# Recommender kernel: layers 2 and 3 regrouped over the tiles, small matmuls moved into the head, layer 3 moved behind the first-layer matmuls

## The chip, the cores and the metric

The kernel runs on one core of a Trainium2 chip. The metric is the device time in microseconds (us) of one execution; each kernel is run several times and the median counts. TensorE is called PE below (its weight loads PEld), ScalarE is ACT, VectorE is DVE, GpSimd is POOL, SyncE is SP.

## The reference

For 2048 pairs of a user and an item, two embedding rows of 256 numbers are gathered and joined to x0 (512 numbers). A small cross network and a three-layer network share them:

```python
x0 = jnp.concatenate([user_emb[user], item_emb[item]], axis=-1)
x1 = x0 * (x0 @ cw1)[:, None] + x0
x2 = x0 * (x1 @ cw2)[:, None] + x1
h = relu(x0 @ dW1 + db1)      # 512 -> 256
h = relu(h @ dW2 + db2)       # 256 -> 128
h = relu(h @ dW3 + db3)       # 128 -> 64
out = jnp.concatenate([x2, h], axis=-1) @ Wo + bo
```

All is float32. The kernel rewrites the cross part so that it needs only three dot products of x0 (with cw1, cw2 and the first 512 rows of Wo), which ride along as extra columns of the first layer.

## The kernel before, in words

The 2048 rows are cut into 16 tiles of 128 (t = 0 to 15). Each tile goes through these steps:

- POOL gathers its user and item rows (two indirect DMAs, line 181) into `x[:, t]`, which ACT has filled beforehand (`fill`, line 208).
- PE transposes the four 128x128 blocks (`transpose_tile`, line 438) into one PSUM bank (`tp`, two banks in turn). ACT copies the bank to `xT_hi`, rounded to the fast float format (`hi_of`, line 212), and DVE subtracts to get the rest, `xT_lo` (`lo_of`, line 289).
- Layer 1 is eight matmuls with `xT_hi` as the stationary operand (`layer1_hi`, lines 463 and 464: against the rounded weights and their rest), and four with `xT_lo` (`layer1_lo`, line 469). The first weight load of `layer1_hi(t)` waits for `hi_of(t)`, those of `layer1_lo(t)` for `lo_of(t)`. ACT copies the result to `h1` (`keep_h1`, line 221).
- PE transposes the two halves of `h1` (`transpose_h1`, line 480) into `hT_bank`.

Layers 2 and 3 work on pairs of tiles, (0, 1) to (14, 15), p = 0 to 7. DVE takes the relu and splits it (`split_h1`, lines 334 and 338: two instructions each). `layer2` is six matmuls of 256 columns (lines 491, 492, 495), ACT applies bias and relu (`keep_h2`, line 229), `layer3` is two matmuls (line 506), and DVE adds b3 (line 346) and takes the weighted sum (line 353). The last pair is not split: its tiles go one at a time through plain float32 matmuls (`transpose_h1_last`, `layer2_last`, `layer3_last`; lines 517, 530, 537), and tile 15's b3 is put into its bank ahead of the matmul (`spread_b3_last`, line 521).

Tiles 0 and 1 are handled in halves in the head (`transpose_early`, `early_layer1_hi`, `early_layer1_lo`). There, too, PE turns the bias rows to columns (`biases_to_columns`, line 408), spreads b3, the last rows of Wo and bo over the partitions (`spread_tail_row`, line 399) and computes what b1 adds to layer 2 (`fold_b1`, line 415). `keep_warm` (line 541) issues matmuls on constant data.

The order on each engine is written out by hand, and each engine works strictly through its own list. Semaphores alone connect them. For PE the list is at lines 543 to 590, for ACT at 231 to 264, for DVE at 311 to 384. From p = 1 on, PE's loop runs: transpose `h1` of tile 2p-2, `layer3(p-2)`, half of `layer1_hi(2p)`, transpose `h1` of tile 2p-1, the other half, `transpose_tile(2p+1)`, `layer1_lo(2p)`, `layer2(p-1)`, `layer1_hi(2p+1)`, `transpose_tile(2p+2)`, `layer1_lo(2p+1)`.

Of the kernel before, what the change touches and what calls it, by code (L numbers as in the profile page):

```python
# [11 lines left out]
P = 128  # L12


def recommender(nc, user_ids, item_ids, user_emb, item_emb, cw1, cw2,
# [11 lines left out]
    PAIRS = TILES // S  # L27
# [4 lines left out]
    LAST = PAIRS - 1  # L32
# [8 lines left out]
    with ExitStack() as ctx:  # L41
# [46 lines left out]
        h1_last = sb("h1_last", [P, S, C2, P])  # L88
        h2 = sb("h2", [P, 2, N])
        z3 = sb("z3", [P, PAIRS, S, H3])  # L90
        y3 = sb("y3", [P, PAIRS, S, H3])
# [15 lines left out]
        hT_last = [[hT_bank[:, 0:P], hT_bank[:, P:2 * P]], [h1p[0][:, 0:P], tp[1][:, 0:P]]]  # L107
        h2_last = [h2_bank[:, 0:P], tp[0][:, 0:P]]
        h3_last = [hT_bank[:, 0:H3], spare_bank[:, 0:H3]]
# [20 lines left out]
        h1_hi_ready, h1_lo_ready, h1_last_ready = sem("h1_hi_ready"), sem("h1_lo_ready"), sem("h1_last_ready")  # L130
# [66 lines left out]
        def _(act):  # L197
# [25 lines left out]
            def keep_h2(p):  # L223
                act.wait_ge(h2_done, p + 1)
                if p == 0:
                    act.wait_ge(b2_ready, 1)
                if p >= 2:
                    act.wait_ge(h3_done, p - 1)
                nc.scalar.activation(h2[:, p % 2, :], h2p, ACT.Relu, bias=b2_folded[:, 0:1]).then_inc(h2_ready, 1)
# [10 lines left out]
            early_hi_of(0, 1)  # L240
            fill(3)
            early_hi_of(1, 0)
            keep_h1(0)
            early_hi_of(1, 1)
            fill(4)
            act.wait_ge(w2_landed, 16)
            nc.scalar.activation(w2_hi[:, :, :], w2[:, :, :], ACT.Copy).then_inc(w2_hi_ready, 1)
            fill(5)
            for p in range(1, PAIRS):
                hi_of(2 * p)  # L250
                keep_h1(2 * p - 1)
                fill(2 * p + 4)
                hi_of(2 * p + 1)
                keep_h1(2 * p)
                fill(2 * p + 5)
                keep_h2(p - 1)
            act.wait_ge(h1_done, TILES)
            for cols in (slice(0, P), slice(P, W)):
                nc.scalar.activation(h1[:, TILES - 1, cols], h1p[(TILES - 1) % 2][:, cols], ACT.Copy).then_inc(h1_last_kept, 1)  # L259
            for s in range(S):  # L260
                act.wait_ge(h2_last_done, s + 1)
                act.wait_ge(h3_done, LAST - 1)
                nc.scalar.activation(h2[:, LAST % 2, s * P:(s + 1) * P], h2_last[s], ACT.Relu,
                                     bias=b2_folded[:, 0:1]).then_inc(h2_last_ready, 1)

        @block.vector
        def _(dve):
# [24 lines left out]
            def early_lo_of(t, table):  # L292
# [22 lines left out]
                                           ALU.mult, ALU.add).then_inc(merged, 1)  # L315
            early_lo_of(0, 0)
            early_lo_of(0, 1)
            early_lo_of(1, 0)
            dve.wait_ge(biasT_done, 1)
            nc.vector.tensor_copy(bias[:, :], biasp).then_inc(bias_ready, 1)  # L320
            dve.wait_ge(tail_spread, 1)
            nc.vector.tensor_copy(tail_rows[:, :], tailp).then_inc(tail_kept, 1)
            dve.wait_ge(bias_ready, 1)
            nc.vector.tensor_scalar(neg_b1[:, :], bias[:, 0:C2], -1.0, None, ALU.mult).then_inc(neg_b1_ready, 1)
            early_lo_of(1, 1)
            dve.wait_ge(w2_hi_ready, 1)
            nc.vector.tensor_tensor(w2_lo[:, :, :], w2[:, :, :], w2_hi[:, :, :].bitcast(f32), ALU.subtract).then_inc(w2_lo_ready, 1)

            def split_h1(p):
                dve.wait_ge(hT_done, S * p + S)  # L330
                if p >= 2:
                    dve.wait_ge(h2_done, p - 1)
                for n in range(C2):
                    nc.vector.tensor_scalar(h1_hi[:, p % 2, n, :], hTp[:, n * N:(n + 1) * N], neg_b1[:, n:n + 1], None,  # L334
                                            ALU.max).then_inc(h1_hi_ready, 1)
                for n in range(C2):
                    dve.wait_ge(h1_hi_ready, C2 * p + n + 1)
                    nc.vector.scalar_tensor_tensor(h1_lo[:, p % 2, n, :], hTp[:, n * N:(n + 1) * N], neg_b1[:, n:n + 1],  # L338
                                                   h1_hi[:, p % 2, n, :].bitcast(f32),
                                                   ALU.max, ALU.subtract).then_inc(h1_lo_ready, 1)  # L340

            def add_b3(p):
                dve.wait_ge(h3_done, p + 1)
                if p == 0:
                    dve.wait_ge(tail_kept, 1)
                nc.vector.tensor_tensor(z3[:, p, :, :], h3p.rearrange("p (s n) -> p s n", s=S),
                                        b3_rows.rearrange("p (a n) -> p a n", a=1).to_broadcast([P, S, H3]),
                                        ALU.add).then_inc(z3_ready, 1)

            def deep_scores(p):  # L350
                dve.wait_ge(z3_ready, p + 1)
                for s in range(S):
                    nc.vector.scalar_tensor_tensor(y3[:, p, s, :], z3[:, p, s, :], 0.0, woh_rows, ALU.max, ALU.mult,
                                                   accum_out=deep[:, p * S + s:p * S + s + 1]).then_inc(deep_ready, 1)

            for p in range(1, PAIRS):
                lo_of(2 * p)
                if p == 1:
                    dve.wait_ge(fold_done, 1)
                    nc.vector.tensor_tensor(b2_folded[:, :], foldp, bias[:, C2:C2 + 1], ALU.add).then_inc(b2_ready, 1)  # L360
                    dve.wait_ge(neg_b1_ready, 1)
                split_h1(p - 1)
                lo_of(2 * p + 1)
                if p >= 2:
                    add_b3(p - 2)
                    deep_scores(p - 2)
            for s in range(S):
                for n in range(C2):
                    dve.wait_ge(hT_last_done, C2 if s == 0 else C2 + n + 1)
                    nc.vector.tensor_scalar(h1_last[:, s, n, :], hT_last[s][n], neg_b1[:, n:n + 1], None,  # L370
                                            ALU.max).then_inc(h1_last_ready, 1)
            add_b3(LAST - 1)
            deep_scores(LAST - 1)

            dve.wait_ge(h3_last_done, 1)
            nc.vector.tensor_tensor(z3[:, LAST, 0, :], h3_last[0], b3_rows, ALU.add).then_inc(z3_ready, 1)
            dve.wait_ge(z3_ready, PAIRS)
            for s, z in enumerate((z3[:, LAST, 0, :], h3_last[1])):
                dve.wait_ge(h3_last_done, s + 1)
                nc.vector.scalar_tensor_tensor(y3[:, LAST, s, :], z, 0.0, woh_rows, ALU.max, ALU.mult,  # L380
                                               accum_out=deep[:, LAST * S + s:LAST * S + s + 1]).then_inc(deep_ready, 1)
# [5 lines left out]
        def _(pe):  # L387
# [84 lines left out]
            def transpose_h1(t):  # L472
                p, s = t // S, t % S
                pe.wait_ge(h1_kept, t + 1)
                if s == 0 and p == 0:
                    pe.wait_ge(early_lo_ready, 3)
                elif s == 0:
                    pe.wait_ge(h1_lo_ready, C2 * p)
                for n in range(C2):
                    last = nc.tensor.transpose(hTp[:, n * N + s * P:n * N + (s + 1) * P], h1[:, t, n * P:(n + 1) * P], ident[:, :])  # L480
                last.then_inc(hT_done, 1)

            def layer2(p):
                if p == 0:
                    pe.wait_ge(w2_lo_ready, 1)
                    pe.wait_ge(bias_ready, 1)
                else:
                    pe.wait_ge(h2_ready, p)
                for c in range(C2):
                    pe.wait_ge(h1_hi_ready, C2 * p + c + 1)  # L490
                    mm(h2p, w2_hi[:, c, :], h1_hi[:, p % 2, c, :], start=(c == 0), stop=False)  # L491
                    mm(h2p, w2_lo[:, c, :], h1_hi[:, p % 2, c, :], start=False, stop=False)  # L492
                for c in range(C2):
                    pe.wait_ge(h1_lo_ready, C2 * p + c + 1)
                    last = mm(h2p, w2_hi[:, c, :], h1_lo[:, p % 2, c, :], start=False, stop=(c == C2 - 1))  # L495
                last.then_inc(h2_done, 1)

            def layer3(p):
                if p == 0:
                    pe.wait_ge(w3_landed, 16)  # L500
                    pe.wait_ge(tail_kept, 1)
                else:
                    pe.wait_ge(z3_ready, p)
                pe.wait_ge(h2_ready, p + 1)
                for s in range(S):
                    last = mm(h3p[:, s * H3:(s + 1) * H3], h2[:, p % 2, s * P:(s + 1) * P], w3[:, :], start=True, stop=True)  # L506
                last.then_inc(h3_done, 1)

            def transpose_h1_last(s):
                for n in range(C2):  # L510
                    if s == 0 and n == 0:
                        pe.wait_ge(h1_kept, TILES - 1)
                        pe.wait_ge(h1_lo_ready, C2 * LAST)
# [98 lines left out]
```

## Time and profile before

| what | value |
|---|---|
| time, median of 3 runs (lowest, highest) | 58.65 us (58.49, 59.15) |
| time of the profiled execution | 58.86 us |
| its span (first to last instruction) | 57.0 us |
| PE busy | 51.8 us (91%) |
| PE weight loads busy | 48.4 us (85%) |
| DVE, ACT, POOL busy | 33.7, 29.2, 34.9 us |
| granted PE clock, mean | 0.992 |

The time holds 1.86 us that lie around the span. Engines run side by side, so busy times do not add up; the engine whose work follows without gaps is the one to look at. Matmuls overlap: one of them takes about 0.28 us from start to end, while the next one ends 0.12 us later. It is therefore the ends, or the starts of the weight loads, that show how fast PE gets on, and not the durations.

### The profile page before, as it was taken

The page shows a single profiled execution, that of the slowest core. Times are in us where ns is not written, and L with a number is a line of the kernel's source. Part 1 is how long each engine was busy: PE and PEld are TensorE (multiplying, and loading weights), DVE is VectorE, ACT ScalarE, POOL GpSimd, SP SyncE. Part 2 cuts the span into 40 slices and gives each one's busy share as a digit, 9 for nine tenths or more (in the row PEclk, how much of TensorE's full clock was granted, in tenths as well). Part 3 has the DMA queues.
Part 4 walks back from the last instruction along what each step waited for, and adds up shares of the span by engine and source line. Part 5 has one row for each costly group of instructions (what it writes and reads, how often), then busy time and mean ns, then how long its engine had stood idle before and what let it go on. Part 6 is the DMA issues. An engine that isn't in the chain of part 4 may idle for free.

```text
span 57.0 us, 1169 instructions
## 1 busy us (share of the span) xinstructions
PE 51.8 (91%) x404; PEld 48.4 (85%) x404; DVE 33.7 (59%) x113; ACT 29.2 (51%) x65; POOL 34.9 (61%) x43
## 2 busy tenths in 40 slices
PE   1999479979999999999999999999999999999930
PEld 1784258869999999999999999999999999899720
DVE  4356863632694269546934891599169736944760
ACT  0099826569556627490938193648506360543500
POOL 6167777776777777777776777777777600001600
PEclk9999999999999999999999999999999999999996
DMA  0175304000000010000000000000000000000000
GB/s 0 16 233 175 62 15 128 20 15 16 8 15 10 15 26 13 11 13 20 10 10 13 19 10 16 11 17 16 17 11 10 16 12 11 0 0 0 0 0 6
DMA packets 2974, 1.45 MB, mean 25 GB/s; under 512 B 1747, under 2 KB 2846, under 8 KB 2969
## 3 DMA queue, kind: packets, MB, share of 16 engines
q0 software_dynamic: 1536, 0.66, 5.7%
q10 hardware_dynamic: 690, 0.53, 3.1%
q1 hardware_dynamic: 742, 0.19, 1.4%
q8 instruction: 3, 0.05, 0.4%
q14 instruction: 3, 0.02, 0.1%
HBM read 4.91 MB, written 0.01 MB: 86 GB/s over the span
## 4 chain that ended last, share of the span: by engine, by line
PE 80%; DMA 8%; issue 4%; DVE 2%; ACT 1%; POOL 0%; DVEq 0%
PE h1p L463 13%; PE h1p L469 12%; PE h1p L464 12%; PE tp L438 11%; PE hT_bank L480 5%; PE h_bank L506 5%; DMA x<-L_rec_item_emb,row_ids 5%; PE h_bank L495 3%; DMA ids<-r_user 3%; PE h_bank L492 3%; PE h_bank L491 3%; PE h1p L449 3%; PE h1p L450 2%; PE h1p L455 1%; PE h_bank L530 1%
## 5 line engine op out<-in xcount | busy, mean ns | idle before, releaser
L181 POOL DMA_INDIRECT x<-L_rec_item_emb,row_ids x16 | 16.4, 1028 | 4.9 <-issue 4.9
L181 POOL DMA_INDIRECT x<-L_rec_user_emb,row_ids x15 | 15.0, 998 | 4.6 <-issue 4.6
L212 ACT ACTIVATE xT_hi<-tp 128x512 fp32r<-128x512 f32 x14 | 8.4, 598 | 15.8 <-PE tp L438 15.8
L463 PE MATMUL h1p<-w_hi,xT_hi 128*128 128x260 f32 x56 | 15.5, 304 | 0.0
L289 DVE TENSOR_TENSOR xT_lo<-tp,xT_hi 128x512 fp32r<-128x512 f32 x14 | 9.6, 685 | 9.1 <-ACT xT_hi L212 9.1
L464 PE MATMUL h1p<-w_lo,xT_hi 128*128 128x260 f32 x56 | 14.4, 283 | 0.0
L464 PEld LDWEIGHTS h1p<-w_lo,xT_hi 128*128 128x128 f32 x56 | 10.6, 190 | 0.0
L463 PEld LDWEIGHTS h1p<-w_hi,xT_hi 128*128 128x128 f32 x56 | 10.6, 189 | 0.0
L469 PE MATMUL h1p<-w_hi,xT_lo 128*128 128x260 f32 x56 | 10.1, 302 | 0.0
L208 ACT ACTIVATE x<-end_rows 128x512 f32<-128x512 f32 x14 | 8.8, 627 | 0.0
L438 PE MATMUL tp<-ident,x 128*128 128x128 f32 x56 | 8.4, 272 | 0.0
L334 DVE TENSOR_SCALAR h_hi<-hT_bank,neg_b 128x256 fp32r<-128x256 f32 x14 | 6.1, 479 | 3.5 <-PE hT_bank L480 3.5
L469 PEld LDWEIGHTS h1p<-w_hi,xT_lo 128*128 128x128 f32 x56 | 7.6, 189 | 0.1
L438 PEld LDWEIGHTS tp<-ident,x 128*128 128x128 f32 x56 | 6.5, 140 | 0.0
L338 DVE SCALAR_TENSOR_TENSOR h_lo<-hT_bank,neg_b,h_hi 128x256 fp32r<-128x256 f32 x14 | 6.1, 474 | 0.0
L221 ACT ACTIVATE h<-h1p 128x260 f32<-128x260 f32 x15 | 5.7, 383 | 0.5 <-PE h1p L469 0.4
L480 PE MATMUL hT_bank<-ident,h 128*128 128x128 f32 x28 | 5.3, 272 | 0.0
L541 PE MATMUL h_bank<-dense 128*128 128x256 bf16 x20 | 3.6, 338 | 1.2 <-DVE dense L268 1.2
L187 POOL TENSOR_SCALAR plus<-h 128x32 f32<-128x32 f32 x1 | 0.3, 306 | 7.1 <-ACT h L259 7.1
L506 PE MATMUL h_bank<-w,h 128*128 128x64 f32 x28 | 3.9, 262 | 0.0
L506 PEld LDWEIGHTS h_bank<-w,h 128*128 128x128 f32 x28 | 3.7, 191 | 0.0
L541 PEld LDWEIGHTS h_bank<-dense 128*128 128x128 bf16 x20 | 2.2, 118 | 1.7 <-DVE dense L268 1.2
(105 smaller groups left out, 75.4 us busy)
## 6 DMA issues: line engine op xcount, KB each, us to landing
w<-L_rec_dW ACTq DMA_DIRECT2D x2, 256.0 KB, 3.1
x<-L_rec_user_emb,row_ids POOLq DMA_INDIRECT x16, 2.5
x<-L_rec_item_emb,row_ids POOLq DMA_INDIRECT x16, 2.4
w<-L_rec_dW SPq DMA_DIRECT2D x1, 128.0 KB, 2.1
vec_rows<-L_rec_cw SPq DMA_DIRECT2D x2, 2.0 KB
w<-L_rec_dW SPq DMA_DIRECT2D x1, 32.0 KB, 1.9
ids<-r_item ACTq DMA_DIRECT2D x1, 8.0 KB, 1.9
ids<-r_user SPq DMA_DIRECT2D x1, 8.0 KB, 1.8
```

Source lines behind the costliest of these rows:

```text
L181: pool.indirect_dma_start(out=x[:, t, table, :], out_offset=None, in_=TABLES[table], in_offset=bass.IndirectOffsetOnAxis(ap=row_ids[:, tab ...
L208: nc.scalar.activation(x[:, t, :, :], end_rows[:, :, :], ACT.Copy).then_inc(filled, 1)
L212: nc.scalar.activation(xT_hi[:, t, :, :], tp[t % 2][:, :], ACT.Copy).then_inc(hi_ready, 1)
L289: nc.vector.tensor_tensor(xT_lo[:, t, :, :], tp[t % 2][:, :].rearrange("p (c n) -> p c n", c=C1), xT_hi[:, t, :, :].bitcast(f32), ALU.subt ...
L334: nc.vector.tensor_scalar(h1_hi[:, p % 2, n, :], hTp[:, n * N:(n + 1) * N], neg_b1[:, n:n + 1], None, ALU.max).then_inc(h1_hi_ready, 1)
L338: nc.vector.scalar_tensor_tensor(h1_lo[:, p % 2, n, :], hTp[:, n * N:(n + 1) * N], neg_b1[:, n:n + 1], h1_hi[:, p % 2, n, :].bitcast(f32), ...
L438: last = nc.tensor.transpose(tp[t % 2][:, wc * P:(wc + 1) * P], x[:, t, table, c * P:(c + 1) * P], ident[:, :])
L463: mm(h1p[t % 2][:, 0:W], xT_hi[:, t, c, :], w1_hi[:, c, :], start=(c == 0), stop=False)
L464: mm(h1p[t % 2][:, 0:W], xT_hi[:, t, c, :], w1_lo[:, c, :], start=False, stop=False)
L469: last = mm(h1p[t % 2][:, 0:W], xT_lo[:, t, c, :], w1_hi[:, c, :], start=False, stop=(c == C1 - 1))
L480: last = nc.tensor.transpose(hTp[:, n * N + s * P:n * N + (s + 1) * P], h1[:, t, n * P:(n + 1) * P], ident[:, :])
L506: last = mm(h3p[:, s * H3:(s + 1) * H3], h2[:, p % 2, s * P:(s + 1) * P], w3[:, :], start=True, stop=True)
```

## The change

- The groups of layers 2 and 3 become: tile 0 alone, the pairs (1, 2) to (13, 14), tile 15 alone (group q = 0 to 8). The pairs are split into two parts as before; the two single tiles use plain float32 matmuls.
- In the head, `biases_to_columns` and `spread_tail_row` move to between the two early transposes of tile 0, in place of one `keep_warm` matmul. `transpose_early(1, 0)` moves ahead of `early_layer1_hi(0, 1)`. The transposes of tile 0's `h1`, `fold_b1` and layer 2 of tile 0 come ahead of `transpose_tile(2)`. The rows of b3 are put into `spare_bank` for two tiles (13 and 14) right after it.
- In the loop, `layer3(q-1)` stands behind all of `layer1_hi(2q+1)` and ahead of `transpose_tile(2q+2)`. `layer3(6)` stands ahead of `transpose_tile(15)`.
- At the end, `layer2` of the pair (13, 14) is cut in two parts with the transposes of tile 15's `h1` between them; then follow layer 2 of tile 15 and both layers 3. Tile 15's b3 is added by DVE, and those of 13 and 14 are in the bank already.
- ACT and DVE lists follow. ACT has `keep_h2(0)` ahead of `hi_of(2)`.

The core of the diff:

```diff
@@ ACT @@
             early_hi_of(0, 1)
+            early_hi_of(1, 0)
             fill(3)
-            early_hi_of(1, 0)
             keep_h1(0)
             early_hi_of(1, 1)
-            fill(4)
...
+            fill(4)
+            keep_h1(1)
+            keep_h2(0)
+            hi_of(2)
             fill(5)
-            for p in range(1, PAIRS):
...
+            fill(6)
+            for q in range(1, PAIRS):
+                hi_of(2 * q + 1)
+                keep_h1(2 * q)
+                fill(2 * q + 5)
+                hi_of(2 * q + 2)
+                keep_h1(2 * q + 1)
+                fill(2 * q + 6)
+                keep_h2(q)
+            hi_of(LAST)
+            keep_h1(LAST - 1)
@@ DVE @@
+            lo_of(2)
+            dve.wait_ge(tail_kept, 1)
+            for q in range(1, PAIRS):
+                lo_of(2 * q + 1)
+                split_h1(q)
+                lo_of(2 * q + 2)
+                add_b3(q - 1)
+                deep_scores(q - 1)
+            add_b3(PAIRS - 1)
+            deep_scores(PAIRS - 1)
+            lo_of(LAST)
+            split_h1(PAIRS)
+            relu_alone(1, hT_last, hT_last_done, (1, 2))
...
+            nc.vector.tensor_tensor(z3[:, LAST, :], h3_last, b3_rows, ALU.add).then_inc(z3_ready, 1)
+            dve.wait_ge(z3_ready, PAIRS + 1)
+            deep_score(LAST, z3[:, LAST, :])
@@ PE @@
+            def layer2_alone(i, out, done):
+                for c in range(C2):
+                    pe.wait_ge(h1_alone_ready, C2 * i + c + 1)
+                    last = mm(out, w2[:, c, :], h1_alone[:, i, c, :], start=(c == 0), stop=(c == C2 - 1))
+                last.then_inc(done, 1)
...
+            def spread_b3_last():
+                pe.wait_ge(early_lo_ready, 2 * EARLY)
                 for s in range(S):
...
+                    mm(h3_pair_last[:, s * H3:(s + 1) * H3], ones[0:1, :], b3_row, start=(s == 0), stop=False, skip_group_check=True)
...
             transpose_early(0, 0)
-            keep_warm(1)
+            biases_to_columns()
+            spread_tail_row()
             transpose_early(0, 1)
             early_layer1_hi(0, 0)
+            transpose_early(1, 0)
             early_layer1_hi(0, 1)
-            transpose_early(1, 0)
             early_layer1_lo(0, 0)
             early_layer1_lo(0, 1)
-            biases_to_columns()
-            spread_tail_row()
             early_layer1_hi(1, 0)
             transpose_early(1, 1)
             early_layer1_lo(1, 0)
+            transpose_h1(0)
+            fold_b1()
             early_layer1_hi(1, 1)
+            early_layer1_lo(1, 1)
+            pe.wait_ge(bias_ready, 1)
+            layer2_alone(0, h2p[:, 0:P], h2_done)
             transpose_tile(2)
-            early_layer1_lo(1, 1)
...
+            spread_b3_last()
+            layer1_hi(2, range(C1))
+            transpose_tile(3)
+            layer1_lo(2)
+            for q in range(1, PAIRS):
+                transpose_h1(2 * q - 1)
+                layer1_hi(2 * q + 1, range(CH))
+                transpose_h1(2 * q)
+                layer1_hi(2 * q + 1, range(CH, C1))
+                layer3(q - 1)
+                transpose_tile(2 * q + 2)
+                layer1_lo(2 * q + 1)
+                layer2_hi(q)
+                layer2_lo(q)
+                layer1_hi(2 * q + 2, range(C1))
+                if q == PAIRS - 1:
+                    layer3(q)
+                transpose_tile(2 * q + 3)
+                layer1_lo(2 * q + 2)
+            transpose_h1(LAST - 2)
+            layer1_hi(LAST, range(CH))
+            transpose_h1(LAST - 1)
+            layer1_hi(LAST, range(CH, C1))
+            layer1_lo(LAST)
+            layer2_hi(PAIRS)
+            transpose_h1_last()
+            layer2_lo(PAIRS)
+            pe.wait_ge(lo_ready, TILES - EARLY - 1)
+            layer2_alone(1, h2_last_p, h2_last_done)
+            layer3_pair_last()
+            layer3_last()
```

In the new numbering PAIRS is 7, LAST is tile 15, `transpose_tile` is line 458, `layer1_lo` line 489, `transpose_h1` line 503, `layer1_hi` lines 483 and 484, `layer3` line 535, `layer2_hi` lines 518 and 519.

What stands on PE between the transposes of an x tile and the first matmul that needs their copy, in the loop of the kernel before (`tp` is the bank of the x transposes, `h1p` that of layer 1, `hT_bank` that of the `h1` transposes, `h_bank` with `w,h` that of layer 3):

```order
L438 MATMUL tp<-ident,x 128x128 x4
L469 MATMUL h1p<-w_hi,xT_lo 128x260 x4
L480 MATMUL hT_bank<-ident,h 128x128 x2
L506 MATMUL h_bank<-w,h 128x64 x2
L463 MATMUL h1p<-w_hi,xT_hi 128x260
```

And in the changed kernel, up to the next tile's transposes:

```order
L458 MATMUL tp<-ident,x 128x128 x4
L489 MATMUL h1p<-w_hi,xT_lo 128x260 x4
L503 MATMUL hT_bank<-ident,h 128x128 x2
L483 MATMUL h1p<-w_hi,xT_hi 128x260
...
L503 MATMUL hT_bank<-ident,h 128x128 x2
...
L535 MATMUL h_bank<-w,h 128x64 x2
L458 MATMUL tp<-ident,x 128x128 x4
```

The two matmuls of layer 3 have left the place between the transposes of tile 2q+1 and its first layer-1 matmul; they stand behind that tile's eight `xT_hi` matmuls.

PE at the end of the kernel before, from tile 15's last layer-1 matmuls on (`h_last` is the relu of a tile that goes alone):

```order
L469 MATMUL h1p<-w_hi,xT_lo 128x260 x4
L517 MATMUL hT_bank<-ident,h 128x128 x2
L506 MATMUL h_bank<-w,h 128x64 x2
L517 MATMUL h1p<-ident,h 128x128
L517 MATMUL tp<-ident,h 128x128
L530 MATMUL h_bank<-h_last,w 128x128 x2
L530 MATMUL tp<-h_last,w 128x128 x2
L537 MATMUL hT_bank<-w,h 128x64
L537 MATMUL spare_bank<-w,h 128x64
```

The same place in the changed kernel (`h_alone` is now the relu of tile 15, `h_hi` and `h_lo` are those of the pair 13, 14):

```order
L489 MATMUL h1p<-w_hi,xT_lo 128x260 x4
L518 MATMUL h_bank<-h_hi,w_hi 128x256
L519 MATMUL h_bank<-h_hi,w_lo 128x256
...
L555 MATMUL h1p<-ident,h 128x128
L555 MATMUL tp<-ident,h 128x128
L524 MATMUL h_bank<-h_lo,w_hi 128x256 x2
L509 MATMUL tp<-h_alone,w 128x128 x2
L546 MATMUL spare_bank<-w,h 128x64 x2
L560 MATMUL hT_bank<-w,h_last 128x64
```

Layer 2 of a split pair now stands behind tile 15's first layer, where an unsplit pair stood; the transposes of tile 14 and one `layer3` of an earlier pair have moved ahead of it.

## Rows read from the trace of the kernel before

**Rows 1.** The page, its first line.

```profile
span 57.0 us, 1169 instructions
```

**Rows 2.** Busy time by stretch: stretch, length, busy (instructions) per engine, granted PE clock, DMA.

```profile
20.00:30.00 10.00, 10.00 (x87) 10.00 (x87) 6.66 (x22) 5.53 (x13) 7.65 (x8) 1.00 0.07 15
...
53.00:57.00 4.00, 1.60 (x11) 1.19 (x9) 1.65 (x12) 0.73 (x2) 0.75 (x3) 0.89 0.02 2
```

**Rows 3.** The chain that ended last, in order: start us, us, engine, tile, line.

```profile
9.83 0.22 PE hT_bank L426 x2
10.05 0.48 PE h1p L455 x4
...
13.18 0.44 PE tp L438 x4
...
14.08 0.34 PE h_bank L415 x4
...
16.26 0.49 PE h1p L469 x4
...
19.42 0.22 PE hT_bank L480 x2
19.64 0.39 PE h_bank L506 x4
...
20.33 0.12 PE h1p L463
...
46.35 0.22 PE hT_bank L480 x2
...
52.70 0.57 PE h_bank L530 x4
```

**Rows 4.** Timeline around 46 us: start us, us, engine, line, what; idle time before it.

```profile
45.27 0.60 PE L438 MATMUL tp<-ident,x 128*128 128x128 f32 x4
...
45.91 0.60 ACT L212 ACTIVATE xT_hi<-tp 128x512 fp32r<-128x512 f32 x1 [0.92 <-PE tp L438]
46.09 0.25 PEld L480 LDWEIGHTS hT_bank<-ident,h 128*128 128x128 f32 x2
46.30 0.52 PEld L506 LDWEIGHTS h_bank<-w,h 128*128 128x128 f32 x4
...
46.75 0.19 PEld L463 LDWEIGHTS h1p<-w_hi,xT_hi 128*128 128x128 f32 x1
```

**Rows 5.** Timeline around 14 us, tile 2's copy and first layer-1 matmul.

```profile
13.66 0.60 ACT L212 ACTIVATE xT_hi<-tp 128x512 fp32r<-128x512 f32 x1
...
14.37 0.19 PEld L463 LDWEIGHTS h1p<-w_hi,xT_hi 128*128 128x128 f32 x1
14.40 0.36 PE L463 MATMUL h1p<-w_hi,xT_hi 128*128 128x260 f32 x1
```

**Rows 6.** Timeline on POOL: the gather of tile 1's user rows.

```profile
6.42 1.00 POOL L181 DMA_INDIRECT x<-L_rec_user_emb,row_ids  x1 [0.30 <-issue]
```

**Rows 7.** Line 181 in that stretch: from a gather's start to its landing.

```profile
DMA to landing us min/median/max: 2.5/2.5/2.5
```

**Rows 8.** Timeline of the end.

```profile
48.55 0.87 DVE L338 SCALAR_TENSOR_TENSOR h_lo<-hT_bank,neg_b,h_hi 128x256 fp32r<-128x256 f32 x2
...
52.88 0.34 DVE L370 TENSOR_SCALAR h_last<-tp,neg_b 128x128 f32<-128x128 f32 x1
...
53.11 0.68 PE L530 MATMUL tp<-h_last,w 128*128 128x128 f32 x4
...
53.83 0.37 ACT L263 ACTIVATE h<-tp,b_folded 128x128 f32<-128x128 f32 x1
54.20 0.22 DVE L376 TENSOR_TENSOR z<-hT_bank,tail_rows 128x64 f32<-128x64 f32 x1 [0.38 <-PE hT_bank L537]
...
54.25 0.43 PE L537 MATMUL spare_bank<-w,h 128*128 128x64 f32 x2
...
54.98 0.17 DVE L384 TENSOR_TENSOR score<-base,deep 128x16 f32<-128x16 f32 x1
```

More of the change, by code:

```diff
@@ L26, in recommender @@
     N = S * P
-    PAIRS = TILES // S
+    PAIRS = TILES // S - 1
     CH = HALF // P
@@ L221, in keep_h1, with keep_h2 @@
                 nc.scalar.activation(h1[:, t, :], h1p[t % 2][:, 0:W], ACT.Copy).then_inc(h1_kept, 1)
-            def keep_h2(p):
-                act.wait_ge(h2_done, p + 1)
-                if p == 0:
+            def keep_h2(q):
+                rows = P if q == 0 else N
+                act.wait_ge(h2_done, q + 1)
+                if q == 0:
                     act.wait_ge(b2_ready, 1)
-                if p >= 2:
-                    act.wait_ge(h3_done, p - 1)
-                nc.scalar.activation(h2[:, p % 2, :], h2p, ACT.Relu, bias=b2_folded[:, 0:1]).then_inc(h2_ready, 1)
+                if q >= 2:
+                    act.wait_ge(h3_done, q - 1)
+                nc.scalar.activation(h2[:, q % 2, 0:rows], h2p[:, 0:rows], ACT.Relu, bias=b2_folded[:, 0:1]).then_inc(h2_ready, 1)
             for table in range(2):
@@ L240, in _ @@
             early_hi_of(0, 1)
+            early_hi_of(1, 0)
             fill(3)
-            early_hi_of(1, 0)
             keep_h1(0)
             early_hi_of(1, 1)
-            fill(4)
             act.wait_ge(w2_landed, 16)
             nc.scalar.activation(w2_hi[:, :, :], w2[:, :, :], ACT.Copy).then_inc(w2_hi_ready, 1)
+            fill(4)
+            keep_h1(1)
+            keep_h2(0)
+            hi_of(2)
             fill(5)
-            for p in range(1, PAIRS):
[L250 to L256, printed above, removed]
+            fill(6)
[9 more added lines that the diff above has]
+            keep_h1(LAST - 1)
             act.wait_ge(h1_done, TILES)
             for cols in (slice(0, P), slice(P, W)):
[L259 to L264, printed above, removed]
+                nc.scalar.activation(h1[:, LAST, cols], h1p[LAST % 2][:, cols], ACT.Copy).then_inc(h1_last_kept, 1)
+            keep_h2(PAIRS)
+            act.wait_ge(h2_last_done, 1)
+            nc.scalar.activation(h2_last[:, :], h2_last_p, ACT.Relu, bias=b2_folded[:, 0:1]).then_inc(h2_last_ready, 1)
         @block.vector
@@ L315, in _, with relu_alone @@
                                            ALU.mult, ALU.add).then_inc(merged, 1)
+            def relu_alone(i, parts, done, counts):
+                for n in range(C2):
+                    dve.wait_ge(done, counts[n])
+                    nc.vector.tensor_scalar(h1_alone[:, i, n, :], parts[n], neg_b1[:, n:n + 1], None,
+                                            ALU.max).then_inc(h1_alone_ready, 1)
             early_lo_of(0, 0)
-            early_lo_of(0, 1)
-            early_lo_of(1, 0)
@@ L325, in _, with split_h1 @@
             early_lo_of(1, 1)
+            dve.wait_ge(neg_b1_ready, 1)
+            relu_alone(0, [hTp[:, n * N:n * N + P] for n in range(C2)], hT_done, (1, 1))
+            dve.wait_ge(fold_done, 1)
+            nc.vector.tensor_tensor(b2_folded[:, :], foldp, bias[:, C2:C2 + 1], ALU.add).then_inc(b2_ready, 1)
             dve.wait_ge(w2_hi_ready, 1)
             nc.vector.tensor_tensor(w2_lo[:, :, :], w2[:, :, :], w2_hi[:, :, :].bitcast(f32), ALU.subtract).then_inc(w2_lo_ready, 1)
[L329 to L332, printed above, removed]
+            def split_h1(q):
+                dve.wait_ge(hT_done, S * q + 1)
+                if q >= 3:
+                    dve.wait_ge(h2_done, q - 1)
@@ L350, in deep_scores @@
[L350 to L366, printed above, removed]
@@ L377, in _, with tiles_of, add_b3 @@
[L377 to L381, printed above, removed]
+            def tiles_of(q):
+                return range(0, 1) if q == 0 else range(2 * q - 1, 2 * q + 1)
+            def add_b3(q):
+                tiles = tiles_of(q)
+                dve.wait_ge(h3_done, q + 1)
+                nc.vector.tensor_tensor(z3[:, tiles[0]:tiles[-1] + 1, :],
+                                        h3p[:, 0:len(tiles) * H3].rearrange("p (s n) -> p s n", n=H3),
+                                        b3_rows.rearrange("p (a n) -> p a n", a=1).to_broadcast([P, len(tiles), H3]),
+                                        ALU.add).then_inc(z3_ready, 1)
@@ L479, in transpose_h1 @@
+                col = 0 if t == 0 else s * P
                 for n in range(C2):
-                    last = nc.tensor.transpose(hTp[:, n * N + s * P:n * N + (s + 1) * P], h1[:, t, n * P:(n + 1) * P], ident[:, :])
+                    last = nc.tensor.transpose(hTp[:, n * N + col:n * N + col + P], h1[:, t, n * P:(n + 1) * P], ident[:, :])
                 last.then_inc(hT_done, 1)
-            def layer2(p):
-                if p == 0:
-                    pe.wait_ge(w2_lo_ready, 1)
-                    pe.wait_ge(bias_ready, 1)
-                else:
[L488 to L496, printed above, removed]
@@ new lines, in layer2_hi, with layer2_lo @@
+            def layer2_hi(q):
+                if q == 1:
+                    pe.wait_ge(w2_lo_ready, 1)
+                pe.wait_ge(h2_ready, q)
+                for c in range(C2):
+                    pe.wait_ge(h1_hi_ready, C2 * (q - 1) + c + 1)
+                    mm(h2p, w2_hi[:, c, :], h1_hi[:, q % 2, c, :], start=(c == 0), stop=False)
+                    mm(h2p, w2_lo[:, c, :], h1_hi[:, q % 2, c, :], start=False, stop=False)
+            def layer2_lo(q):
+                for c in range(C2):
+                    pe.wait_ge(h1_lo_ready, C2 * (q - 1) + c + 1)
+                    last = mm(h2p, w2_hi[:, c, :], h1_lo[:, q % 2, c, :], start=False, stop=(c == C2 - 1))
+                last.then_inc(h2_done, 1)
@@ new lines, in layer3 @@
+            def layer3(q):
+                if q == 0:
+                    pe.wait_ge(w3_landed, 16)
+                    pe.wait_ge(b2_ready, 1)
+                else:
+                    pe.wait_ge(z3_ready, q)
+                pe.wait_ge(h2_ready, q + 1)
+                for s in range(1 if q == 0 else S):
+                    last = mm(h3p[:, s * H3:(s + 1) * H3], h2[:, q % 2, s * P:(s + 1) * P], w3[:, :], start=True, stop=True)
+                last.then_inc(h3_done, 1)
+            def spread_b3_last():
+                pe.wait_ge(early_lo_ready, 2 * EARLY)
+                for s in range(S):
+                    mm(h3_pair_last[:, s * H3:(s + 1) * H3], ones[0:1, :], b3_row, start=(s == 0), stop=False, skip_group_check=True)
@@ L507, in layer3, with layer3_pair_last, transpose_h1_last @@
+            def layer3_pair_last():
+                pe.wait_ge(h2_ready, PAIRS + 1)
+                for s in range(S):
+                    last = mm(h3_pair_last[:, s * H3:(s + 1) * H3], h2[:, PAIRS % 2, s * P:(s + 1) * P], w3[:, :],
+                              start=False, stop=(s == S - 1), skip_group_check=True)
                 last.then_inc(h3_done, 1)
-            def transpose_h1_last(s):
+            def transpose_h1_last():
+                pe.wait_ge(h1_kept, TILES - 1)
+                pe.wait_ge(lo_ready, TILES - EARLY)
@@ L520, in spread_b3_last @@
-            def spread_b3_last():
-                mm(h3_last[1], ones[0:1, :], b3_row, start=True, stop=False)
-            def layer2_last(s):
-                if s == 0:
-                    pe.wait_ge(h2_ready, LAST)
-                else:
-                    pe.wait_ge(lo_ready, TILES - EARLY - 1)
-                for c in range(C2):
-                    pe.wait_ge(h1_last_ready, C2 * s + c + 1)
-                    last = mm(h2_last[s], w2[:, c, :], h1_last[:, s, c, :], start=(c == 0), stop=(c == C2 - 1))
-                last.then_inc(h2_last_done, 1)
```

116 lines of the change are left out of this document (39 added, 77 removed).

## The prediction

> **What bounds the kernel now.** I read the first line of the page, then the busy time by stretch, then the chain that ended last, then the timeline at the places that the change touches. The span is 57.0 us of a 58.86 us execution [rows 1]. The reader is to see in the stretch 20 to 30 us that PE and its weight loads are both busy for all of 10.00 us, at the full clock of 2.4 GHz, while DVE, ACT and POOL have over two tenths of the time free; only the end, 53 to 57, has PE idle for more than half [rows 2]. The chain then shows how even this is: the transposes of the even tile's `h1` come at 19.42 and again, five pairs later, at 46.35 [rows 3]. That is 26.93 / 5 = 5.39 us a pair. Its content is 24 layer-1 matmuls at 0.12, eight x transposes (two times 0.44), four `h1` transposes (two times 0.22), six of layer 2 at 0.12 and layer 3 at 0.39: 2.88 + 0.88 + 0.44 + 0.72 + 0.39 = 5.31 us. So PE bounds the middle with hardly a gap, and a change can gain in the head and at the end only, where PE waits. It can lose anywhere.
>
> The amount of PE work is nearly the same before and after: 16 tiles through layer 3, seven split pairs and two single tiles through layer 2. Only one more b3 matmul comes in, and one constant matmul goes.
>
> **The middle.** PE transposes an x tile, ACT copies it, and the first weight load of `layer1_hi` needs the copy. In the trace the transposes that start at 45.27 end at 45.87, ACT starts at 45.91 and needs 0.60, to 46.51 [rows 4]. How long the weight load takes to notice is shown once, at tile 2, where PE did have to wait: the copy ends at 13.66 + 0.60 = 14.26, the weight load starts at 14.37 (0.11 later) and its matmul ends at 14.40 + 0.36 = 14.76 [rows 5]. So from the end of the x transposes to the earliest possible weight load there are 0.04 + 0.60 + 0.11 = 0.75 us, and to that matmul's end 1.14 us. At 46 us the load could have started at 46.62, and did so at 46.75 [rows 4]: what covered the wait was `layer1_lo` (0.48), two `h1` transposes (0.22) and layer 3 (0.39).
>
> The change takes layer 3 out of this cover. The weight loads of the `h1` transposes start at 46.09 and the next one follows at 46.30 [rows 4]. In the new order this next one is that of `layer1_hi`, and it can't start before 46.62. That is a stall of 0.32 us. By the ends it is the same: cover 0.48 + 0.22 + 0.12 = 0.82 against 1.14. What is late behind it is everything, since PE works in order and has no spare time in the pair; the next x transposes come later by as much, and the next copy too, so nothing is caught up. ACT is not to blame (it sat idle for 0.92 us before this copy [rows 4]) and cannot start earlier. The place exists for each odd tile from 3 to 15: 7 x 0.32 = **+2.24 us**. The even tiles are safe: layer 2, 0.72 us, is in their cover. Behind the moved layer 3 I see no cost: it needs `keep_h2(q-1)`, which ACT has issued right behind the layer 2 of the pair before, over a us earlier.
>
> From above I bound a stall by 0.37 (the 5.39 of the trace against the sum of 5.31 may hold a small wait that stays where it is), from below by 0.08: the array itself is done with the `h1` transposes at 46.57, by the chain (46.35 + 0.22), and if it could take up the late weights at once, only 46.62 + 0.03 - 46.57 would be lost. I take 0.32, because in rows 5 a late first load is followed by its matmul's end 0.39 later, and not by a shorter one.
>
> The Trainium skill ("TensorE: Matmul & The Clock Gate", Step-by-step: what each phase is for) has it that PE pulls weight loads ahead of matmuls in flight, so that they hide behind them. Taken alone, this would let the lead of the weight loads swallow the stall; that is the lower bound of 0.08 above. The row of tile 2 speaks against it, since a load that waits for a semaphore has nothing to be pulled ahead with.
>
> **The head.** I follow PE to the end of tile 2's last layer-1 matmuls, which is 16.26 + 0.49 = 16.75 before [rows 3]. After the change: the early transposes of tile 1's first half stand ahead of tile 0's second half and need the gather that starts at 6.42 and lands 2.5 us later, at 8.92 [rows 6, 7]. With 0.11 us to notice, 0.39 from a late load to its matmul's end [rows 5] and 0.11 for the second, they end at 9.5 (before at 9.83 + 0.22 = 10.05 [rows 3]). Moved into the gap while PE waits for tile 0's item rows, the bias and tail-row matmuls cost nothing; without that gap they would cost about 0.5. Then, with the prices of rows 3: four matmuls and four (0.48 each) to 10.48; four of tile 1 to 10.96; two transposes 0.22, two matmuls 0.24, two `h1` transposes 0.22, the fold 0.34 to 11.98. Tile 1's second half needs its copy first (an estimate of 0.38, between half and all of the 0.60 of rows 4): its first matmul ends at 11.18 + 0.04 + 0.38 + 0.50 = 12.10, the fourth at 12.46; two more to 12.70; layer 2 of tile 0 with 0.57 to 13.27; the transposes of tile 2 (0.44) to 13.71. Now comes the same wait as in the middle, bare: 1.14 to 14.85, and only the b3 matmuls stand beside it, which is why I cost them at nothing (0.4 to 0.7 us without that cover). Seven more matmuls at 0.12 to 15.69, tile 3's transposes to 16.13, four matmuls to 16.6. So this point comes **0.15 us earlier**, with layer 2 of tile 0 and b3 done in addition, and one pair of `h1` transposes not yet done.
>
> **From there to the end.** Six passes of the loop at 5.39 = 32.34, plus layer 3 of pair 6 (0.39) less half of the first layer 3 (one tile, 0.20): 32.53, to the end of `layer1_lo(14)`. Then, without the stall: `h1` transposes of 13 (0.22), four matmuls (0.48), those of 14 (0.22): 0.92. From here DVE sets the pace: it starts 0.04 later and needs 0.88 (two of line 334, at the price of 338) and 0.87 for the pair's split [rows 8], to 2.71, then two relus of tile 15, of which the second ends about 0.64 later, 3.35. PE's own work to this point is shorter (0.48 + 0.48 for tile 15's layer 1, 0.48 for the pair's layer 2, then the transposes). The rest goes by the steps of before: the relu that ends at 53.22 was followed by layer 2's end at 53.79 (0.57), ACT's copy to 54.20 (0.41), layer 3's end at 54.68 (0.48), and the last addition's end at 55.15 (0.47) [rows 8]. New is tile 15's b3 addition ahead of its sum, 0.26. Sum: 3.35 + 0.57 + 0.41 + 0.48 + 0.26 + 0.47 = 5.54. This tail I bound by 0.4 on either side.
>
> The end without stalls: 16.6 + 32.53 + 5.54 = 54.67, against 55.15 before: **-0.48**. With stalls: -0.48 + 2.24 = **+1.76 us**. Made against the profiled execution this is 58.86 + 1.76 = 60.6; that execution lay 0.21 over the median of the runs shown, so the median goes from 58.65 to **60.4 us**.
>
> **The rivals.**
> 1. *The cover holds* (the side of not slower). Place: the first weight load of tiles 3, 5 to 15. If the pulled-ahead loads leave only 0.08 of each stall, the sum is -0.48 + 0.56 = +0.1: 58.7; if nothing is left of it, 58.2. For it speaks that the weight load due at 46.30 would stand 0.27 us ahead of the end of the transposes before it, 46.57; against it, rows 5. It decides from 0.15 us a tile: below that the whole stays within 1% (0.59 us), and below 0.07 the change is no loss.
> 2. *Faster.* No stalls, and the head gains more: tile 3's rows are there early enough for its transposes to end 0.3 us sooner if ACT's copy of tile 2 isn't late behind `keep_h2(0)`. Then -0.48 - 0.3 = -0.8: 57.9.
> 3. *The clock.* It is granted in full through the middle, and falls only in the stretch 53 to 57 with PE idle for 2.4 of 4 us [rows 2]. If seven short stalls or the constant matmul taken out of the head let it fall to 1.2 GHz for the length of one pair, that pair takes twice 5.39 us: 60.4 + 5.4 = 65.8. Against it: where it did fall, PE was idle for over half of the stretch.
>
> **How the numbers follow.** Forecast with stalls of about 0.3: 0.70. Rival 1: 0.17. Rival 2: 0.09. Rival 3: 0.04. About what a measurement of this kernel tells from no change is 1%. Slower by over 1% are the forecast and rival 3, 0.74; within 1% is rival 1, 0.17; faster is rival 2, 0.09. Around the forecast, stalls of 0.25 to 0.37 and the tail's 0.4 give 59.8 to 61.0; for 8 in 10 the range must take in most of rival 1, so it runs from 58.3 to 61.0.
>
> **What would show it.** In the changed trace: each odd tile's first weight load of line 483 has idle time of about 0.3 us before it and starts 0.11 us after ACT's copy ends; a pair takes 5.7 us and not 5.39; tile 2's last layer-1 matmuls end near 16.6; from `layer1_lo(14)`'s end to the last addition there are some 5.9 us, stall included, with DVE's split ahead of PE's last steps. Wrong would be a pair of 5.4 us: then the lead of the weight loads covers the copy. Wrong in the head would be transposes of tile 1 that are released well after 9.0.

## The result, and the profile after

The changed kernel took 59.84 us (median of 4 runs, 59.62 to 60.67) beside 58.57 us of the kernel before in the same comparison: 1.27 us more. The ratio, 1.019 with a 95% interval of 1.0108 to 1.0272, is taken without the slow execution of 60.67 us, which is the profiled one, and stands for 1.1 us. On another occasion it took 59.83 us beside 58.62, ratio 1.0223 (1.0164 to 1.0283). So it is slower by 1.1 to 1.3 us.

The first profile of the changed kernel has a span of 58.9 us and one event that held PE up: a gather that lands 3.8 us after its start, where 2.5 us is usual. It is the item half of tile 5. First the weight load that waits for it in the timeline, then what line 185 says of the gather that starts at 17.93:

```profile
21.77 0.20 PEld L458 LDWEIGHTS tp<-ident,x 128*128 128x128 f32 x2 [0.82 <-DMA x<-L_rec_item_emb,row_ids]
```

```profile
DMA to landing us min/median/max: 3.8/3.8/3.8
```

A second profile of the same kernel (called `after_again`) is free of it, with a span of 57.9 us, and is used from here on. Its busy time by stretch, the same two stretches as in [rows 2]:

```profile
20.00:30.00 10.00, 9.84 (x83) 9.42 (x83) 6.15 (x20) 5.07 (x13) 7.56 (x9) 1.00 0.06 12
53.00:57.00 4.00, 2.16 (x14) 1.72 (x14) 1.81 (x11) 0.84 (x2) 1.09 (x4) 1.00 0.01 1
```

The weight loads now have 0.58 us of 10 free, where they had none, and 83 matmuls fit in where 87 did; the clock is full in both. PE's matmul row, at 9.84, nearly hides this: read the weight loads. What they waited for stands in the list of waits (who waited for whom: total us, times, longest):

```profile
PEld h1p L483 <- issue: 2.3, 8, 0.3
```

Eight waits, 0.3 us each: tile 2's and those of the seven odd tiles. The timeline shows one, tile 13's, and answers to [rows 4]:

```profile
43.16 0.60 PE L458 MATMUL tp<-ident,x 128*128 128x128 f32 x4
...
43.80 0.60 ACT L216 ACTIVATE xT_hi<-tp 128x512 fp32r<-128x512 f32 x1 [0.92 <-PE tp L458]
43.98 0.24 PEld L503 LDWEIGHTS hT_bank<-ident,h 128*128 128x128 f32 x2
...
44.51 0.19 PEld L483 LDWEIGHTS h1p<-w_hi,xT_hi 128*128 128x128 f32 x1 [0.29 <-issue]
44.54 0.36 PE L483 MATMUL h1p<-w_hi,xT_hi 128*128 128x260 f32 x1
```

The x transposes end at 43.76, ACT copies from 43.80 to 44.40, and the weight load starts 0.11 us later. Nothing is issued between the `h1` transposes' loads and this one, because layer 3 is no longer there. "issue" as the releaser means that the view found no instruction that ended just then; by the timeline it is ACT's copy, 0.11 us before.

The chain of that profile gives the pace, as [rows 3] does for before (start, us, what):

```profile
15.89 0.47 PE h1p L489 x4
...
20.83 0.43 PE tp L458 x4
...
26.45 0.44 PE tp L458 x4
...
43.33 0.44 PE tp L458 x4
...
44.24 0.22 PE hT_bank L503 x2
44.54 0.36 PE h1p L483
...
49.77 0.48 PE h1p L489 x4
```

From 20.83 to 43.33 are four pairs: 5.62 us a pair, against 5.39. Tile 13's first layer-1 matmul ends at 44.90, which is 0.44 after the end of the `h1` transposes (44.46) where a step is 0.12: the stall is 0.32 us by the ends. Tile 2's last layer-1 matmuls end at 16.36 (15.89 + 0.47), against 16.75 before. From the end of `layer1_lo(14)`, 50.25, to the last addition's end are 5.81 us; the timeline of that end answers to [rows 8]:

```profile
52.32 0.87 DVE L357 SCALAR_TENSOR_TENSOR h_lo<-hT_bank,neg_b,h_hi 128x256 fp32r<-128x256 f32 x2
...
53.52 0.34 DVE L328 TENSOR_SCALAR h_alone<-tp,neg_b 128x128 f32<-128x128 f32 x1
...
53.73 0.52 PEld L509 LDWEIGHTS tp<-h_alone,w 128*128 128x128 f32 x4 [0.30 <-issue]
...
54.48 0.37 ACT L273 ACTIVATE h_last<-tp,b_folded 128x128 f32<-128x128 f32 x1 [0.34 <-PE tp L509]
...
55.37 0.22 DVE L399 TENSOR_TENSOR z<-hT_bank,tail_rows 128x64 f32<-128x64 f32 x1
...
55.89 0.17 DVE L404 TENSOR_TENSOR score<-base,deep 128x16 f32<-128x16 f32 x1
```

PE's loads for tile 15's layer 2 sit idle for 0.30 us until DVE, busy with the pair's split, gets to tile 15's relus.

### The profile page after: what moved, and what is told of

The parts are those of the page before. It is cut to its first block, busy times and chain, and to the rows that moved or that the text cites. A ratio compares the mean times of both kernels' runs of the same rounds, so it can differ in the third digit from the quotient of the medians.

```text
span 58.9 us, 1168 instructions
## 1 busy us (share of the span) xinstructions
PE 52.6 (89%) x405; PEld 48.0 (82%) x405; DVE 34.2 (58%) x113; ACT 29.4 (50%) x65; POOL 34.6 (59%) x43
## 4 chain that ended last, share of the span: by engine, by line
PE 62%; POOL 16%; issue 7%; DMA 6%; ACT 3%; DVE 1%
POOL x L185 16%; PE h1p L483 11%; PE h1p L489 10%; PE h1p L484 9%; PE tp L458 8%; DMA x<-L_rec_item_emb,row_ids 6%; PE hT_bank L503 4%; PE h_bank L535 4%; PE h_bank L564 4%; PE h_bank L524 3%; PE h_bank L518 2%; PE h_bank L519 2%; PE spare_bank L415 1%; ACT x L240 1%; ACT end_rows L238 1%
## 5 line engine op out<-in xcount | busy, mean ns | idle before, releaser
L234 ACT ACTIVATE h<-h_bank,b_folded 128x256 f32<-128x256 f32 (+1 forms) x8 | 3.7, 461 | 1.4 <-PE h_bank L524 1.3
L503 PEld LDWEIGHTS hT_bank<-ident,h 128*128 128x128 f32 x30 | 3.7, 140 | 0.0
```

The source lines that it names most:

```text
L503: last = nc.tensor.transpose(hTp[:, n * N + col:n * N + col + P], h1[:, t, n * P:(n + 1) * P], ident[:, :])
```

## The experiments

Times are compared with runs of the kernel before on the same chip.

### Layer 3 back into the cover

`e1_l3_between`:

```diff
                 transpose_h1(2 * q - 1)
+                layer3(q - 1)
                 layer1_hi(2 * q + 1, range(CH))
                 transpose_h1(2 * q)
                 layer1_hi(2 * q + 1, range(CH, C1))
-                layer3(q - 1)
```

> The changed kernel with layer3(q-1) put back between the transposes of h1 and layer1_hi(2q+1), all else as changed. Cover theory (layer 3 used to hide ACT's copy): the idle time before the first weight load of line 483 goes from 0.29 us to nothing for tiles 3 to 13 and stays at tile 15; a pair takes 5.39 us instead of 5.62, so 6 x 0.23 = 1.4 us less than the changed kernel, about 58.4 us. Rival (the loss is in the new head and tail, the gaps are covered anyway): within 0.3 us of the changed kernel, about 59.6.

Measured: 58.46 us beside 58.73, ratio 0.9948 (0.9913 to 0.9983). The list of waits has two entries left, tile 2 and tile 15:

```profile
PEld h1p L483 <- issue: 0.6, 2, 0.3
```

and the chain shows the pair back at its old length (two pairs from 28.99 to 39.76, 5.385 each). It also shows the step of the first layer-1 matmul behind layer 3, 0.18 us where the others take 0.12:

```profile
27.36 0.39 PE h_bank L535 x4
27.76 0.18 PE h1p L483
...
28.99 0.44 PE tp L458 x4
...
39.76 0.44 PE tp L458 x4
```

One moved call takes back 1.4 us of the changed kernel's time and puts it a little under the kernel before. The rival that the head and the tail cost the time falls.

### Layer 3 ahead of the transposes of `h1`

`e2_l3_first`:

```diff
+                layer3(q - 1)
                 transpose_h1(2 * q - 1)
                 layer1_hi(2 * q + 1, range(CH))
                 transpose_h1(2 * q)
                 layer1_hi(2 * q + 1, range(CH, C1))
-                layer3(q - 1)
```

> The changed kernel with layer3(q-1) ahead of the transposes of h1, so that it is still in the cover but layer1_hi follows the h1 transposes. Cover theory: no idle time for tiles 3 to 13, about 58.4 us or less. If, beside that, layer 3's two matmuls cost 0.06 us more when a first-layer weight load (0.19 us) follows their 64-column matmuls, a pair takes 5.33 us here against 5.39 with layer 3 in between; if not, both take 5.39. Rival (loss in head and tail): about 59.6 us.

Measured: 58.42 us beside 58.73, ratio 0.9962 (0.9923 to 1.0). The chain:

```profile
27.62 0.23 PE hT_bank L503 x2
27.84 0.12 PE h1p L483
...
29.02 0.44 PE tp L458 x4
...
39.67 0.44 PE tp L458 x4
```

That is 5.325 us a pair, 0.06 less than with layer 3 in between, as the second guess had it: the first layer-1 matmul, now behind the `h1` transposes, takes 0.12 us. The times of the two kernels, 58.42 and 58.46, do not tell them apart; only the pace in the profile does.

### The kernel before with the cover taken away

`e3_before_bare`:

```diff
-                if p >= 2:
-                    layer3(p - 2)
                 layer1_hi(2 * p, range(CH))
                 transpose_h1(2 * p - 1)
                 layer1_hi(2 * p, range(CH, C1))
+                if p >= 2:
+                    layer3(p - 2)
```

> The kernel before with nothing changed but layer3(p-2) moved behind all of layer1_hi(2p). Cover theory: idle time of about 0.3 us appears before the first weight load of tiles 4 to 14 (six of them), a pair takes 5.62 us, and the kernel gets 6 x 0.23 = 1.4 us slower than before, about 60.0 us. Rival (loss in head and tail alone): as before, 58.6.

Measured: 60.05 us beside 58.73, ratio 1.0243 (1.0202 to 1.0283). Its list of waits and one of the waits in its timeline:

```profile
PEld h1p L463 <- issue: 1.7, 6, 0.3
```

```profile
41.20 0.60 ACT L212 ACTIVATE xT_hi<-tp 128x512 fp32r<-128x512 f32 x1 [0.83 <-PE tp L438]
...
41.91 0.19 PEld L463 LDWEIGHTS h1p<-w_hi,xT_hi 128*128 128x128 f32 x1 [0.29 <-issue]
```

The move alone, without head, tail or regrouping, costs 1.3 us. It suffices for the whole slowdown.

### Still less cover

`e5_less_cover`:

```diff
-                transpose_h1(2 * q - 1)
                 layer1_hi(2 * q + 1, range(CH))
+                transpose_h1(2 * q - 1)
                 transpose_h1(2 * q)
```

> The changed kernel with one more thing taken out of the cover: transpose_h1(2q-1), 0.22 us, moves behind the first half of layer1_hi(2q+1). Cover theory: the idle time before tile 2q+1's first weight load grows from 0.29 to 0.51 us for tiles 3 to 13, a pair takes 5.84 us, 6 x 0.22 = 1.3 us slower than the changed kernel, about 61.1 us. If the wait were not ACT's copy but something tied to the order (a bank, a mode switch of PE), the time would stay near 59.8.

Measured: 61.18 us beside 58.73, ratio 1.0465 (1.0402 to 1.0528). The wait before tile 9's first weight load in the timeline, and two pairs of the chain:

```profile
34.01 0.19 PEld L483 LDWEIGHTS h1p<-w_hi,xT_hi 128*128 128x128 f32 x1 [0.48 <-issue]
```

```profile
26.99 0.45 PE tp L458 x4
...
38.67 0.45 PE tp L458 x4
```

The pair takes 5.84 us, 0.22 more than the changed kernel's 5.62: the length of the `h1` transposes that left the cover. The idle time grew by 0.19 and not 0.22. A wait whose length follows the cover is no matter of a bank or of PE's modes.

### The changed kernel again, and layer 2 as a cover for tile 2

> The changed kernel once more, for a profile in which no gather lands late. The first profile had one landing 3.8 us after its start where 2.5 is usual, with 0.8 us of PE idle behind it. Without it: span about 58.0 us, the pairs 5.62 us apart, time about 59.8.

Measured: 59.83 us beside 58.62, span 57.9 us, pairs 5.62 us apart, as shown above.

`e4_l2_covers_tile2`:

```diff
             # PE
+            transpose_tile(2)
             layer2_alone(0, h2p[:, 0:P], h2_done)
-            transpose_tile(2)
             spread_b3_last()
             # ACT
+            hi_of(2)
             keep_h2(0)
-            hi_of(2)
```

> The changed kernel with layer 2 of tile 0 behind transpose_tile(2) instead of ahead of it, and keep_h2(0) behind hi_of(2) on ACT. If tile 2's copy is as bare as the loop's, layer 2's 0.45 to 0.57 us then stands beside it: tile 2's first weight load comes 0.3 to 0.45 us earlier, and so does all behind it, about 59.4 us. If the gather of tile 2 or 3 holds PE there (rival), tile 2's or 3's transposes wait for it and at most 0.1 us is gained.

Measured: 59.67 us beside 58.62, ratio 1.019 (1.0116 to 1.0265). The changed kernel in the same comparison had 59.83, so nothing is settled by the times. The timelines show it: tile 2's first weight load with its wait in `after_again`,

```profile
13.40 0.52 PEld L541 LDWEIGHTS spare_bank<-tail_row,ones 1*128 1x128 f32 x4 [0.17 <-issue]
...
14.22 0.19 PEld L483 LDWEIGHTS h1p<-w_hi,xT_hi 128*128 128x128 f32 x1 [0.30 <-issue]
```

and without one in this kernel:

```profile
14.07 0.19 PEld L483 LDWEIGHTS h1p<-w_hi,xT_hi 128*128 128x128 f32 x1
```

The load comes 0.15 us earlier, less than expected. The b3 matmuls already covered part of the copy, so only 0.30 of idle time was there to take. And the head of this profile ran 0.09 late: tile 1's layer 1 ends at 12.68 by the chain, in `after_again` at 12.59. Counted from there, tile 3's transposes come 0.24 us sooner (15.30 against 15.45). Tile 2's transposes had no wait for their gather.

### The small matmuls back in their old place

`e6_rows_late`:

```diff
             # PE
             transpose_early(0, 0)
-            biases_to_columns()
-            spread_tail_row()
+            keep_warm(1)
...
             early_layer1_lo(0, 1)
+            biases_to_columns()
+            spread_tail_row()
```

(DVE's copies of them move behind `early_lo_of(0, 1)`.)

> The changed kernel with the bias and tail-row matmuls back behind tile 0's first layer and the constant matmul back in their old place. If the move hid them in PE's wait for tile 0's item rows, they cost their 0.5 to 0.6 us again, about 60.3 us; if they cost nothing in the old place either (rival: the gathers bound the head), the time stays at 59.8.

Measured: 60.46 us beside 58.62, ratio 1.0303 (1.0261 to 1.0344), so 0.63 us above the changed kernel. In its profile tile 2's transposes start at 13.27, in `after_again` at 12.87. The move into PE's wait for tile 0's rows is worth its 0.4 to 0.6 us here.

`e8_before_rows_early` makes that move in the kernel before, with DVE's copies of them:

```diff
             transpose_early(0, 0)
-            keep_warm(1)
+            biases_to_columns()
+            spread_tail_row()
             transpose_early(0, 1)
...
             early_layer1_lo(0, 1)
-            biases_to_columns()
-            spread_tail_row()
```

> The kernel before with only the bias and tail-row matmuls moved between the early transposes of tile 0 (in place of the constant one), DVE's copies of them following. If the move is worth its 0.4 to 0.6 us by itself: about 58.1 us, and the regrouping of layers 2 and 3 is worth nothing beside it. Rival: tile 2's transposes already start as their gather lands (12.92 in the trace of before), so PE only waits there instead; then the time stays within 0.3 us of before, and it takes tile 0's layer 2 in that place to make use of the move.

Measured: 58.44 us beside 58.67, ratio 0.9957 (0.9933 to 0.998). Only about 0.2 us of the 0.6 arrive. In its timeline, the weight loads of tile 1's two layer-1 halves wait for ACT's copies, and tile 2's transposes for their gather:

```profile
10.31 0.19 PEld L449 LDWEIGHTS h1p<-w_hi,xT_hi 128*128 128x128 f32 x1 [0.27 <-issue]
...
11.81 0.19 PEld L449 LDWEIGHTS h1p<-w_hi,xT_hi 128*128 128x128 f32 x1 [0.50 <-issue]
...
12.76 0.20 PEld L438 LDWEIGHTS tp<-ident,x 128*128 128x128 f32 x2 [0.21 <-DMA x<-L_rec_item_emb,row_ids]
```

The wait of 0.50 us is not new: the kernel before has it too, at 12.43. New are those of 0.27 and 0.21 us. From the first weight load of tile 0's item half to the end of tile 2's transposes are 13.20 - 8.81 = 4.39 us here and 13.62 - 9.07 = 4.55 before, so 0.16 us are gained. PE came earlier and found nothing ready. In the changed kernel, tile 0's `h1` transposes, the fold and its layer 2 stand behind tile 1's first half, and the move is worth more there.

### Everything covered

`e9_before_both` is `e8_before_rows_early` with `layer3(p - 2)` ahead of `transpose_h1(2 * p - 2)`.

> The same, and layer3(p-2) ahead of the transposes of h1 instead of behind them. If a first-layer weight load behind layer 3's short matmuls costs 0.05 us (the pair took 5.38 with that order and 5.33 without), six pairs give 0.3 us more: a pair of 5.33 us and a time about 0.3 us under the kernel without this second edit. If the 0.05 was tied to the new grouping, the pair stays at 5.39.

Measured: 58.19 us beside 58.67, ratio 0.9935 (0.99 to 0.9971). Its chain has the pair at 5.335 us, so the 0.05 does not hang on the grouping:

```profile
28.74 0.44 PE tp L438 x4
...
39.41 0.44 PE tp L438 x4
```

`e7_all_covered` is the changed kernel with the edits of `e2_l3_first` and `e4_l2_covers_tile2`, and with `layer3(6)` moved from ahead of `transpose_tile(15)` to behind `layer1_lo(14)`, where it covers tile 15's copy (DVE's sums for it move behind `relu_alone(1, ...)`).

> The changed kernel with layer3(q-1) ahead of the h1 transposes, layer3(6) moved to cover tile 15's copy, and layer 2 of tile 0 covering tile 2's. Cover theory: all seven stalls gone (7 x 0.3, of which 0.23 to 0.3 counts) and 0.3 to 0.45 at tile 2: about 57.6 us, which is faster than both. Rival (the gathers come 2.6 us a tile and PE now catches up with them): idle time moves to the waits for the gathers in the first tiles, and the time stays near 58.2.

Measured: 58.01 us beside 58.62, ratio 0.9871 (0.98 to 0.9941). Its profile had a late gather again at tile 5, 0.67 us of PE's time, so it was run once more:

> The changed kernel with all seven copies covered and tile 2's too, once more beside the two others, for a profile without a late gather: span about 55.9 us, pairs 5.33 us apart, no idle time before any first weight load of line 483, time about 57.7 us.

Measured: 57.90 us beside 58.67, ratio 0.9883 (0.9821 to 0.9945), span 56.1 us. Its list of waits has no line for line 483 at all. This is the fastest kernel of the study, 1.2% under the kernel before and 1.9 us under the changed one. The times are 0.4 and 0.2 us above the 57.6 and 57.7 us expected.

## Why the prediction came out as it did

It said slower, 60.4 us, +1.76; measured were +1.27 and +1.21, inside the range of 58.3 to 61.0. The direction and the main mechanism were right; the size was half a microsecond too large, and one effect of the move was missed. By its steps:

- **The stall.** Its place, its seven tiles and its working (0.04 + 0.60 + 0.11 us from the transposes to the weight load) are as forecast. The size was 0.32 a tile, and by the ends that is what tile 13 shows; the idle time of the weight loads is 0.29. The 0.11 us was not shown only once before, as the prediction has it: a weight load of tile 1 at 12.43 in the trace of before, with 0.50 us of idle time ahead of it, starts 0.12 us after its copy's end at 12.31. That the weight loads' lead does not swallow it, as rival 1 had it, is shown by the experiments that take cover away and give it back. The Trainium skill's rule of pulled-ahead weight loads ("TensorE: Matmul & The Clock Gate", Step-by-step: what each phase is for) fits the loads that are free to go: that of layer 3 started at 46.30 in the trace of before, 0.27 us ahead of the end of the transposes before it. The loads shown here that waited for ACT's copy started 0.11 us after it ended, and not earlier.
- **"Behind the moved layer 3 I see no cost."** This missed a gain. A pair had been 5.39 us with a content of 5.31 by the prediction's own sum, and it left the difference where it was. Most of it belonged to layer 3's place: a first-layer matmul right behind layer 3 takes 0.18 us and not 0.12, and the pair is 0.05 to 0.06 us longer than with transposes there. So each pair lost 0.23 net and not 0.32; it was forecast at 5.39 + 0.32 = 5.71 and took 5.62. Of these 0.09 us, the 0.03 that layer 3's place leaves over are not traced to a step. Six such passes are nearly all of the error here: from tile 2's last layer-1 matmuls to the end of `layer1_lo(14)`, forecast 32.53 + 6 x 0.32 = 34.45 us, measured 50.25 - 16.36 = 33.89.
- **The head.** Forecast 0.15 us earlier, measured 0.39 (16.36 against 16.75). Tile 0's layer 2 was priced at 0.57, from a row that held a wait for a relu; the chain of `after_again` has it at 0.44. The gathers of the first tiles also started a little earlier in this execution, 6.29 against 6.42 for tile 1's user rows.
- **The tail.** Forecast 5.86 us with its stall, measured 5.81, with DVE's split setting the pace as said.
- **The rivals.** Rival 2 wanted more from the head: with the wait at tile 2 covered, 0.15 to 0.24 us came. Rival 3 wanted a lower clock: it stayed full, at 1.00, in the stretches shown and in those of `after_again` where PE waited.

The three terms miss by 0.24, 0.56 and 0.05, together 0.85 by the ends of the two profiles. The medians differ from the forecast by only 0.5, because the profiled execution of before was itself 0.2 to 0.3 above the medians of before and that of `after_again` 0.1 below its own. This part of the closeness is luck.

Where the gain went: the head came 0.39 us earlier, but the loop took 6 x 0.23 = 1.4 us back, and tile 15's stall stands in the tail. With layer 3 in the cover again the kernel is 0.5% faster than before (`e1_l3_between`), and with all covers in place 1.2%. Not all of this is the regrouping of layers 2 and 3. The moved small matmuls alone give 58.44 us (`e8_before_rows_early`), as fast as `e1_l3_between` with 58.46, where tiles 2 and 15 still wait 0.3 us each. With layer 3 moved as well, the old grouping takes 58.19 us (`e9_before_both`) and the new one with all covers 57.90 (`e7_again`). So the regrouping seems to be worth 0.3 us, but the executions of the two kernels overlap (58.00 to 58.69, and 57.74 to 58.42).

## What to carry to other kernels

On an engine that works strictly in order and has no gaps, what stands between a producer and the consumer of its copy is a cover, and its length is a budget: here 0.75 us from the last transpose to the weight load. Before a piece is moved, add up what stays in each such place; the old profile shows the need in the places where the engine did wait. When work is put forward, look at what is ready there: moving matmuls into a gap helped only with other ready work to fill the time that it freed.

## What the runs showed of the hardware that was not expected

- A 128x128 weight load of the fast float format takes 0.19 us. Behind layer 3's 64-column matmuls, a first-layer matmul made the pair 0.05 to 0.06 us longer than transposes did in that place, in both groupings (5.385 against 5.325, and 5.39 against 5.335). By the chain it is the first of these matmuls, with 0.18 us for 0.12 (`e1_l3_between`; the trace of before has the same at 46.97). That the short matmuls don't hide the long load is my reading of it; no run changed their width.
- In each profile at least one gather lands late: the usual 2.5 us, at most 3.2 to 4.0. Mostly a tile's slack takes it. Three of the profiles lost 0.5 to 0.8 us of PE's time to it at tile 5, where the gathers are least ahead of PE, and these executions are the longer ones.
